# Turning attention probabilities on VectorE and through memory in a two-layer kernel

**Profiler page.** How to read it: one execution, slowest core, us unless ns; L and a number is a source line. 1 busy time by engine, 2 the same in 40 slices (tenths; PEclk the granted TensorE clock), 3 DMA queues, 4 the chain that set the end, 5 groups by cost and what they waited for, 6 DMA issues and landing times.

```text
span 1086.1 us, 21396 instructions
## 1 busy us (share of the span) xinstructions
PE 1081.5 (100%) x6376; PEld 957.6 (88%) x6376; DVE 746.5 (69%) x1842; ACT 561.8 (52%) x1690; POOL 741.4 (68%) x1030
## 2 busy tenths in 40 slices
PE   9999999999999999999999999999999999999999
PEld 8888878998998898889888988898899889988987
DVE  7598965567767666776667666666667666676675
ACT  4445221134745555556556646654665466555663
POOL 4777567997938972977487648864795579379911
PEclk9999999999999999999999999999999999999999
DMA  5111342111200210111011101110111022001102
GB/s 174 40 59 41 105 137 68 57 37 40 79 20 20 79 40 21 40 60 39 20 59 40 39 19 59 40 39 19 60 48 49 0 60 73 25 16 57 45 1 78
DMA packets 23875, 54.39 MB, mean 50 GB/s; under 512 B 3424, under 2 KB 4000, under 8 KB 23648
## 3 DMA queue, kind: packets, MB, share of 16 engines
q1 hardware_dynamic: 23488, 52.84, 15.2%
q10 hardware_dynamic: 288, 0.52, 0.1%
HBM read 51.26 MB, written 2.10 MB: 49 GB/s over the span
## 4 chain that ended last, share of the span: by engine, by line
PE 96%; POOL 3%; DVE 1%; issue 0%; ACT 0%; POOLq 0%; DVEq 0%
PE banks L186 28%; PE banks L187 28%; PE banks L188 28%; PE banks L2074 4%; PE banks L2093 3%; PE banks L2065 3%; POOL acc L534 1%; PE banks L1315 1%; POOL form_lo L1639 0%; PE banks L1177 0%; DVE mixed L883 0%; PE banks L1365 0%; POOL form_hi L1637 0%; POOL tT_lo L540 0%; POOL wc_lo L488 0%
## 5 line engine op out<-in xcount | busy, mean ns | idle before, releaser
L1639 POOL TENSOR_TENSOR form_lo<-wqk_stage,form_hi 128x256 fp32r<-128x256 f32 x192 | 141.7, 738 | 16.0
L1693 POOL TENSOR_SCALAR vf_hi<-wvo_stage 128x512 fp32r<-128x512 f32 (+1 forms) x48 | 26.3, 547 | 168.3 <-PE banks L188 155.0
L1973 ACT ACTIVATE prob<-prob,top 128x128 f32<-128x128 f32 (+1 forms) x256 | 115.7, 460 | 15.9 <-DVE top L2002 15.7
L1979 ACT ACTIVATE prob<-prob,inv 128x128 f32<-128x128 f32 (+1 forms) x256 | 102.7, 451 | 38.5 <-DVE inv L2008 38.5
L2002 DVE CUSTOM_DVE_ANT_0 prob<-banks,mask 128x128 f32<-128x128 f32 (+1 forms) x256 | 81.3, 355 | 59.4 <-PE banks L188 46.4
L2020 DVE TENSOR_TENSOR acc<-acc,banks 128x512 f32<-128x512 f32 x129 | 86.8, 677 | 35.9 <-PE banks L188 35.7
L186 PE MATMUL banks<-tT_hi,form_hi 128*128 128x512 f32 x256 | 105.6, 412 | 0.0
L187 PE MATMUL banks<-tT_lo,form_hi 128*128 128x512 f32 x256 | 100.2, 391 | 0.0
L188 PE MATMUL banks<-tT_hi,form_lo 128*128 128x512 f32 x256 | 100.1, 391 | 0.0
L186 PE MATMUL banks<-wo_hi,oT_hi 128*128 128x512 f32 x240 | 95.9, 400 | 0.0
L188 PE MATMUL banks<-wo_hi,oT_lo 128*128 128x512 f32 x240 | 93.6, 390 | 0.0
(11 more groups left out here) (351 smaller groups left out, 3730.1 us busy)
## 6 DMA issues: line engine op xcount, KB each, us to landing
wqk_stage<-in_w_qk SPq DMA_DIRECT2D x32, 512.0 KB, 3.2
wvo_stage<-in_w_v SPq DMA_DIRECT2D x34, 256.0 KB, 2.7
wvo_stage<-in_w_o SPq DMA_DIRECT2D x32, 256.0 KB, 2.7
wd_stage<-in_w_down SPq DMA_DIRECT2D x22, 256.0 KB, 2.6
gu_stage<-in_w_gu SPq DMA_DIRECT2D x10, 512.0 KB, 3.3
out<-acc SPq DMA_DIRECT2D x7, 256.0 KB, 2.0
acc<-in_x SPq DMA_DIRECT2D x6, 256.0 KB, 6.5
tab<-in_w_comb SPq DMA_DIRECT2D x1, 1300.0 KB, 6.0
```

The source lines that it names most:

```text
L1639: nc.gpsimd.tensor_tensor(form_lo[:, part], src[:, :], as_f32(form_hi[:, part]), ALU.subtract).then_inc(form_ready, 1)
L1973: ins = nc.scalar.activation(pr, pr, ACT.Exp, bias=top[:, n % 2, r:r + 1], scale=-1.0, accum_out=total[:, n % 2, r:r + 1])
L1979: ins = nc.scalar.activation(pr, pr, ACT.Copy, scale=inv[:, n % 2, r:r + 1])
```

**Timings so far.**

| What | Value |
|---|---|
| time, median of 3 runs | 1088.01 us (1087.8 to 1088.04) |
| span of the profiled execution | 1086.1 us (a time of its own is not listed for it) |
| busy TensorE / weight loads | 1081.5 us (100%) / 957.6 us (88%) |
| busy VectorE / ScalarE / GpSimd | 746.5 us (69%) / 561.8 us (52%) / 741.4 us (68%) |
| granted TensorE clock | 9 or more tenths of full speed in all 40 slices |
| chain that ended last, by engine | PE 96%, POOL 3%, DVE 1% |
| chain, the transposes (line 2074) | 3.9% of the span, 384 instructions |
| hardware queue q1 | 23,488 packets, 52.84 MB, 15.2% of 16 DMA engines |

**Computes.**

```python
q = jnp.einsum('bsd,de->bse', hidden_states, wq).reshape(B, S, H, DQ)
kv = jnp.einsum('bsd,de->bse', hidden_states, wkv)
k = kv[..., :H * DN].reshape(B, S, H, DN)
v = kv[..., H * DN:H * (DN + DV)].reshape(B, S, H, DV)
scores = jnp.einsum('bqhd,bkhd->bhqk', q[..., :DN], k) * scale
scores = jnp.where(causal[None, None], scores, NEG_INF)
probs = jax.nn.softmax(scores, axis=-1)
attn = jnp.einsum('bhqk,bkhd->bqhd', probs, v).reshape(B, S, H * DV)
return jnp.einsum('bse,ed->bsd', attn, wo)
```

**Change tried.** For 118 of the 128 pairs a step Z takes the place of T: VectorE transposes the probabilities within blocks of 32 x 32 into a new tile (`probT`), one DMA on SyncE's queue writes that tile (192 KB) to a buffer in memory, and four more DMAs on the same queue read it back so that the blocks of 32 stand in their turned places (pieces of 96 elements). A step H then makes the high part on ScalarE and the low part on VectorE from the landed tile; the second block of keys is read by TensorE from the landed tile as it is, without a copy. The other 10 pairs (five each in the first and the last group) keep the turn by TensorE (steps T and U). The tiles of probabilities and of their high and low parts have one buffer in place of two. The loads of weights in the groups are issued by ScalarE (steps D and K), no longer by SyncE. The loop over the middle groups is written out, and the order of all steps is a new one, given as text.

```diff
-def with_pairs(slots, first=False):
-
-    steps = []
-    for p, fill in enumerate(slots):
-        older = [] if first and p == 0 else [p - 1]
-        late = [p - 2] if p % 2 and not (first and p == 1) else []
-        steps += [("S", p)] + [("E", n) for n in late] + [("T", n) for n in older] + [("X", p)]
-        steps += fill[:1] + [("R", p)] + fill[1:]
-        steps += [("O", n) for n in older]
-    return steps
...
-MIDDLE_SLOTS = [
-    [("L", 0, P5), ("P", 0, P3), ("W", 0, 2), ("L", 0, P3), ("P", 1, P1), ("W", 0, 3)],
-    [("P", 1, P6), ("P", 1, P2), ("W", 0, 4), ("L", 1, P2)],
-    [("P", 1, P7), ("W", 0, 5), ("P", 1, P4)],
...
+BY_DIGIT = {"1": P1, "2": P2, "3": P3, "4": P4, "5": P5, "6": P6, "7": P7}
+
+
+def listed(text):
+
+    steps = []
+    for word in text.split():
+        kind, rest = word[0], word[1:].split(".")
+        if kind in "PLQM":
+            steps.append((kind, int(rest[0]), BY_DIGIT[rest[1]]))
+        else:
+            steps.append((kind, *(int(n) for n in rest)))
+    return steps
+
+
+MIDDLE = listed("""
+    S0 L0.5 H-2 X0 D0 D1 P0.3 P1.1 R0 Z0
+    S1 W0.0 O-2 K2 H-1 W0.1 X1 R1 L0.3 P1.6 P1.2 Z1 W0.2 O-1 E-1 L1.2
+    S2 P1.7 H0 X2 R2 W0.3 W0.4 Z2 P1.4
+    S3 L1.4 O0 H1 W0.5 X3 R3 P1.5 Z3 L1.5 O1 W0.6 D2 K3 W0.7 H2
+    S4 E1 X4 P1.3 R4 Z4
+    S5 L1.3 D3 Q0.1 O2 X5 R5 Q0.6 H3 Q0.2 P2.1 Z5 D4 M0.2 Q0.7 O3
+    S6 E3 H4 X6 R6 Q0.4 D5 Z6 P2.6 M0.4 K4 O4 P2.2
+    S7 H5 X7 L2.2 P2.7 R7 P2.4 L2.4 O5 E5 H6 P2.5 Z7
+    S8 L2.5 X8 P2.3 W1.0 O6 R8 W1.1 Z8 L2.3 Q0.5 M0.5 W1.2 H7
+    S9 Q0.3 Q1.1 X9 P3.1 R9 O7 Z9 H8 E7 M0.3 Q1.6 Q1.2
+    S10 X10 R10 P3.6 O8 M1.2 Z10
+    S11 H9 K5 Q1.7 X11 R11 Q1.4 P3.2 M1.4 W1.3 L3.2 P3.7 P3.4 O9 Z11 L3.4 H10 W1.4 E9
+    S12 X12 Q1.5 R12 P3.5 M1.5 O10 Z12 L3.5
+    S13 W1.5 D6 Q1.3 H11 M1.3 X13 R13 P3.3 Z13 L3.3 W1.6 P4.1 W1.7 D7 O11 H12
+    S14 E11 P4.6 X14 R14 P4.2 Z14
+    S15 L4.2 O12 H13 P4.7 X15 R15 P4.4 L4.4 O13 P4.5 Z15 E13
+""")
+LAST = listed("""
+    H-2
...
+    S11 L3.4 H9 X11 P3.5 W1.0 W1.1 O9 H10 E9 O10 R11
+    S12 T11 U11 X12 R12 L3.5 P3.3 W1.2
+    S13 O11 E11 T12 U12 X13 R13 L3.3 W1.3 W1.4
+    S14 O12 T13 U13 X14 R14 W1.5 W1.6 O13 E13
+    S15 T14 U14 X15 W1.7 R15 W2.0 W2.1 O14 T15 U15 W2.2 O15 E15 W2.3 W2.4 W2.5 W2.6
+""")
+LAST = LAST + [
     ("W", 2, NT - 1, slice(0, HALF_D)), ("W", 2, NT - 1, slice(HALF_D, DM))]
...
-        with eng.Fori(1, NG - 1) as g:
+        for g in range(1, NG - 1):
             body(g, MIDDLE)
...
-        yield 0, prob[:, p % 2, 0:P], banks[:, S + p % 2, 0:P], mask[:, P:2 * P]
-        yield 1, prob[:, p % 2, P:3 * P], banks[:, S + p % 2, 2 * P:4 * P], mask[:, :]
+        yield 0, prob[:, 0:P], banks[:, S + p % 2, 0:P], mask[:, P:2 * P]
+        yield 1, prob[:, P:3 * P], banks[:, S + p % 2, 2 * P:4 * P], mask[:, :]
+
...
+    def by_block(ap):
+
+        return ap.rearrange("p (b a i) -> p b a i", a=BLOCKS, i=P // BLOCKS)
+
+    def landed(n):
+
+        return pT[:, n % 2].rearrange("p (a b i) -> p b a i", a=BLOCKS, b=3)
+
+    def second_keys(n):
+
+        return landed(n)[:, 2]
...
+        def bounce_pair(g, steps, n):
+
+            turn = bounces(g, n)
+            sp.wait_ge(block_turned, turn + 1)
+            if landings(g, n) > 64:
+                sp.wait_ge(bounce_in[n % 2], landings(g, n) - 64)
+            sp.dma_start(bounce[n % 2], probT[:, :]).then_inc(bounce_out, 16)
+            sp.wait_ge(bounce_out, 16 * (turn + 1))
+            if g * PAIRS + n >= 2:
+                sp.wait_ge(o_done, g * PAIRS + n - 1)
+            side = P // BLOCKS
+            for c in range(BLOCKS):
+                sp.dma_start(
+                    pT[c * side:(c + 1) * side, n % 2].rearrange("j (a n) -> j a n", a=BLOCKS),
+                    bounce[n % 2][:, c * 3 * side:(c + 1) * 3 * side].rearrange("(a j) n -> j a n", a=BLOCKS),
+                ).then_inc(bounce_in[n % 2], 16)
 
         def group(g, steps):
-            order = LAST_PIECES if steps is LAST else PIECES
-            for i, task in enumerate(order):
-                load_vo(g, i, source(g, i if steps is not LAST else 0, task))
-                for h in QK_LOADS.get(i, ()):
-                    if h < GH or steps is not LAST:
-                        load_qk(g, h)
+            for step in steps:
+                kind, n = step[0], step[1]
+                if kind == "Z":
+                    bounce_pair(g, steps, n)
...
+        def load_qk(g, h):
+            if h >= RING:
+                act.wait_ge(form_ready, g * (GH * NP) + (h - 1) * NP)
+            act.dma_start(wqk_stage[:, h % RING], w_qk[head(g, h)]).then_inc(qk_loaded[h % RING], 16)
+
+        def load_vo(g, i, src):
+            act.wait_ge(vo_ready, pieces(g, i) - RING)
+            act.dma_start(wvo_stage[:, i % RING], src).then_inc(vo_loaded[i % RING], 16)
...
+                if kind == "D":
+                    load_vo(g, n, source(g, n if steps is not LAST else 0, order[n]))
+                elif kind == "K":
+                    load_qk(g, n)
...
-                elif kind == "T":
-                    act.wait_ge(t_done, g * PAIRS + n + 1)
-                    nc.scalar.activation(p_full[:, n % 2], banks[:, S + n % 2, 2 * P:3 * P], ACT.Copy)
-                    nc.scalar.activation(pT_hi[:, n % 2], banks[:, S + n % 2, 0:2 * P],
-                                         ACT.Copy).then_inc(pT_hi_done, 1)
+                elif kind == "U":
+                    act.wait_ge(t_done, turned(g, n))
+                    if n:
+                        act.wait_ge(o_done, g * PAIRS + n)
+                    nc.scalar.activation(second_keys(n), by_block(banks[:, S + n % 2, 0:3 * P])[:, 2], ACT.Copy)
+                    nc.scalar.activation(pT_hi[:, :], banks[:, S + n % 2, 0:2 * P], ACT.Copy).then_inc(pT_hi_done, 1)
+                elif kind == "H":
+                    act.wait_ge(bounce_in[n % 2], landings(g, n))
...
                 if kind == "S":
 
                     dve.wait_ge(s_done, g * PAIRS + n + 1)
+                    if is_turned(g, n - 1):
+                        dve.wait_ge(t_done, turned(g, n - 1))
+                    elif n or steps is not FIRST:
+                        dve.wait_ge(block_turned, bounces(g, n - 1) + 1)
...
-                elif kind == "T":
+                elif kind == "Z":
+                    dve.wait_ge(norm_done, g * PAIRS + n + 1)
+                    if bounces(g, n):
+                        dve.wait_ge(bounce_out, 16 * bounces(g, n))
+                    nc.vector.transpose(probT[:, :], prob[:, :].rearrange("p (b c n) -> p c b n", b=3,
+                                                                          c=BLOCKS)).then_inc(block_turned, 1)
+                elif kind == "U":
                     dve.wait_ge(pT_hi_done, g * PAIRS + n + 1)
-                    nc.vector.tensor_tensor(pT_lo[:, n % 2], banks[:, S + n % 2, 0:2 * P],
-                                            as_f32(pT_hi[:, n % 2]), ALU.subtract).then_inc(pT_ready, 1)
+                    nc.vector.tensor_tensor(pT_lo[:, :], banks[:, S + n % 2, 0:2 * P],
+                                            as_f32(pT_hi[:, :]), ALU.subtract).then_inc(pT_ready, 1)
+                elif kind == "H":
+                    dve.wait_ge(pT_hi_done, g * PAIRS + n + 1)
+                    nc.vector.tensor_tensor(by_block(pT_lo[:, :]), landed(n)[:, 0:2], by_block(as_f32(pT_hi[:, :])),
+                                            ALU.subtract).then_inc(pT_ready, 1)
...
+                    if is_turned(g, n - 2):
+                        pe.wait_ge(pT_ready, g * PAIRS + n - 1)
+                    elif n >= 2 or steps is not FIRST:
+                        pe.wait_ge(s_top, g * PAIRS + n - 1)
...
-                        ins = nc.tensor.transpose(banks[:, S + n % 2, part], prob[:, n % 2, part], ident[:, :])
+                        ins = nc.tensor.transpose(banks[:, S + n % 2, part], prob[:, part], ident[:, :])
...
-                    matmul3(nc, banks[:, O, cols], v_hi[:, b, d], v_lo[:, b, d], pT_hi[:, n % 2], pT_lo[:, n % 2],
+                    matmul3(nc, banks[:, O, cols], v_hi[:, b, d], v_lo[:, b, d], pT_hi[:, :], pT_lo[:, :],
                             True, False)
 
-                    ins = nc.tensor.matmul(banks[:, O, cols.start + P:cols.stop], v_full[:, b, d], p_full[:, n % 2],
+                    ins = nc.tensor.matmul(banks[:, O, cols.start + P:cols.stop], v_full[:, b, d], second_keys(n),
                                            start=False, stop=True)
                     ins.then_inc(o_done, 1)
...
+    bounce = nc.dram_tensor("bounce", (2, P, 3 * P), F32, kind="Internal").ap()
...
-        pair_sb = place(ctx, ("prob", [P, 2, 3 * P], F32), ("p_full", [P, 2, P], F32),
-                        *split("pT", [P, 2, 2 * P]), ("top", [P, 2, 2], F32), ("total", [P, 2, 2], F32),
+        pair_sb = place(ctx, ("prob", [P, 3 * P], F32), ("probT", [P, 3 * P], F32),
```

(112 more changed lines are left out.)

11 lines of the change are left out of this document (removed).

**Forecast.** TensorE was taken to bound the attention, busy in every microsecond of the profiled stretch, so work taken from it shortens the kernel. The sum was 1088 - 39 + 7 = 1056 us, between 1045 and 1082.

**Outcome.** New time over old: 0.9955, so close to no change.

The changed kernel took 1083.28 us (median of 4 runs, 1081.42 to 1084.8) against 1087.93 us before (median of 4, 1087.8 to 1088.04). The ratio is 0.9955 with a 95% interval of 0.9941 to 0.9969: faster by 4.7 us, where 32 were forecast. The profiled execution took 1084.37 us, its span is 1082.5 us.

What follows compares the result with a forecast made beforehand.

Steps and rivals of the forecast that it cites:

- 39 us off TensorE: Attention on TensorE: three transposes and the slower start of the product behind them gone, 0.33 us a pair, 118 pairs.
- 7 us of new waiting: Waiting added in the attention: 0.06 us a pair allowed for single buffers, ScalarE's waits ahead of loads, and collisions with 512 KB loads.
- The trip itself: Turned tile through memory: some 6 us from Z to H with the issues, close to one pair's slot, mostly hidden.
- strongest rival: Trip clearly longer than a slot, ScalarE stands at H: 0.6 us a pair, 71 us, 1120 us; any slowdown over 0.2%: 0.13.
- the stop at the loads: ScalarE's waits ahead of its loads, named among things taking slack away, within the 0.06 us a pair allowed.
- VectorE's load: VectorE's transposes: estimated 0.63 us each, 74 us over the kernel, about 78% of its time in the attention, below TensorE.
- The written-out loop: Loop over the groups: should cost nothing, since the first group, written out before, ran with TensorE full.

**Why the prediction was wrong.**

The prediction had two terms: 39 us off TensorE, and 7 us of new waiting. It forecast 1056 us, at most 1082; the kernel took 1083.3 us. In the sentence "Most of it should be hidden; I allow 0.06 us of new waiting for a pair, 7 us", the waiting was mis-sized: it measured 1083.3 - (1088 - 39) = 34 us, 0.29 us a pair. The 7 us were an allowance that no row gave, and the largest part of the miss, the places of the steps in the new order, was not among its reasons.

**The main cause of the measured outcome** is that in the new order of steps TensorE stands ahead of the scores, waiting for the low parts of keys and queries (kT_lo, qT_lo) that VectorE makes behind ScalarE. Take the distance from the start of each matmul to the next, less the usual one for its shape: this excess grew by 35 us in all, from 0.4 to 24.0 us ahead of the scores and from nothing to 7.2 us ahead of the product that needs the turned probabilities. Three runs show what it hangs on. With the trip through memory and nearly all of VectorE's transposes cut out, 23.4 us were still there. With the loads of weights back on SyncE's queue as well, 15.0 us. With the old order of steps (and its loop) and the same kind of new parts in it, 1.2 us. So some 14 us come with the new order and some 8 with the loads. A shorter TensorE alone doesn't bring these waits: in the kernel before, with nothing but the transposes left out, the excess ahead of the scores stayed at 0.4 us.

**The work taken off TensorE was right.** Three transposes and the slower start of the product behind them, 0.33 us a pair, were to give 39 us for 118 pairs; read over all 128 pairs of the kernel before, they take 0.336 us. In that kernel, with nothing but the transposes left out, the time fell by 33.6 us to 1054.5 us, of 42.

**No single part took the gain back.** Undoing one part after the other gave, from 1083.3 us down:

| Undone or left | us | How it was measured |
|---|---|---|
| the trip through memory and VectorE's transposes | 7.3 | both cut out: 1076.0 us |
| loads of weights issued by ScalarE | 9.1 | back on SyncE's queue: 1066.9 us |
| the new order of steps (with the written-out loop), net | 6.0 | old order with the new parts: 1057.6 us, less 3.3 us for ten pairs more |
| splits from the landing tile, single buffers, transposes of 32 columns | 3.1 | old order with the old parts: 1054.5 us |
| waits of the old order without the transposes | 8.6 | 1054.5 us against 1046 us, the full 42 us |

They add up to 34 us. Each is the step from one kernel to the next, in this sequence, and known to some 2.5 us; in another sequence the shares could differ, as the first line shows: the trip alone taken out gave 5.2 us, the transposes alone 7.7, both 7.3. The order's 6.0 us are a net figure: the new order stood 15.0 us ahead of the scores and hardly at the output projection, the old one 1.2 us ahead of the scores and 8.8 us at the output projection, for the low part of the output weights that GpSimd makes.

**The loads on ScalarE** are the largest single piece in this sequence, 9.1 us: a load may only be issued when GpSimd has freed the staging buffer, and ScalarE stood up to 4.2 us at it, with all its work behind it. On SyncE's queue two such waits lasted 298 us and 225 us in sum, and the kernel was faster. But the trips were out of that kernel. In the changed one they go through SyncE's queue, where a waiting load would hold them up, and what the loads would cost there was not measured.

**The trip itself took what was forecast, and mattered less than feared.** About 6 us from the transpose to the split of the landed tile were estimated; the 118 trips took 5.0 to 9.3 us from the end of the transpose to the landing, 5.9 in the median. The split began after 7.4 us in the median, mostly because its turn in ScalarE's list came later; in 32 places ScalarE stood for the landing, 41.0 us in all. Yet with the trip taken out the kernel gained only 5.2 us (6.5 us between executions with the same clock). The prediction's strongest rival was this wait of ScalarE in its fixed order; the stop at the loads, which it named in half a sentence among the things that "take slack away", was worth more.

**VectorE's load.** 74 us were estimated for the transposes, 67.7 us measured (574 ns each). Its busy time rose by 66 us to 75% of the span, 78% in the middle groups as forecast. Cutting nearly all of the transposes gave 7.7 us. One cost was not foreseen: the subtraction that makes pT_lo took 26 us more over 118 pairs, now that it reads two tiles in SBUF.

**The written-out loop** was held to cost nothing, because the first group ran full before. That could not show what the new order would do: the first group was full in the old one. No run here has the loop alone changed, so its own share stays open inside the 6.0 us. What of these 6.0 us falls to which step of the order is open too: later scores (with some of the splits later as well) removed all 19 waits for kT_lo at the scores and brought longer ones, 1080.8 us in place of 1066.9.

**What to carry to other kernels.**

When an engine is busy to the last microsecond, the work taken from it is an upper bound of the gain. To find where a gain went, leave out the removed work alone from the old kernel first; that one run says how much the old order can give, 33.6 of 42 us here, and which waits come next (here those for GpSimd). A new order of steps is a change of its own: before forecasting, follow the chain into each step that waits (here product, combine, copy, split, scores) through the new list, and compare it with the work that the list puts beside it. A DMA that must wait for another engine costs what stands behind it in the program that issues it; put it on a queue with nothing urgent behind it.

**What the runs showed of the hardware that was not expected.**

- The subtraction that makes pT_lo (256 columns) took 412 to 426 ns, 419 in the median, when it read PSUM and SBUF; reading two tiles in SBUF it took 382 to 1543 ns, 442 in the median and 638 in the mean, 26 us more over 118 pairs. With the turned tile in SBUF but no trips at all (old order, new parts) it still took 414 to 1073 ns, so the trips aren't the cause. GpSimd is: in the 40 pairs where no GpSimd instruction was under way when it started it took 419 ns in the mean and at most 427, in the other 78 it took 750 in the mean, and all 61 that took over 440 ns ended 267 to 284 ns after the end of a GpSimd instruction. In the kernel before it took 419 ns with or without one under way. The Trainium skill, "SBUF — State Buffer", section "SBUF: two separate sides", says that VectorE with two inputs in SBUF and a GpSimd instruction that reads SBUF take one pair of ports in turns, each for a whole instruction. The trace agrees with it, by the ends of those 61.
- A pause of TensorE of 1.54 us, with VectorE and the others at work, was followed by 3.4 us at 1.2 GHz, in the changed kernel and in the one without the trip. The length of the pause alone doesn't decide it: six pauses of 1.73 us in the kernel with the scores later left the clock at 1.00, and of six traces with a pause of 1.87 us near the end two had such a stretch behind it.
- The same 512 KB took 4.3 us to land in place of 3.2, at a DMA share of 0.35 of 16 engines in place of 0.14. With the trips taken out, and with them the small pieces (384 bytes), it took 3.7 us at a share of 0.12. So the trips account for about half of it; what the rest is stays open.
